# Merging a transformer block's preparation stage into its attention block

### Which function is being tuned?

```python
# x: (2, 1024, 512); 16 heads of 32; 64 experts, top 6; float32
mod = (_silu(L0_c) @ L0_wmod).reshape(L0_c.shape[0], 6, 1, -1)
sa, ca, ga, sb, cb, gb = (mod[:, 0], mod[:, 1], mod[:, 2], mod[:, 3], mod[:, 4], mod[:, 5])
ga = (2 * (ga >= 0) - 1) * jnp.maximum(jnp.abs(ga), 0.25)
gb = (2 * (gb >= 0) - 1) * jnp.maximum(jnp.abs(gb), 0.25)
h = _layernorm(x, axis=-1) * (1 + ca) + sa
x = x + ga * _L0_attn_ref(h, L0_attn_w_qkv, L0_attn_b_qkv, L0_attn_w_out, L0_attn_b_out)
h = _layernorm(x, axis=-1) * (1 + cb) + sb
x = x + gb * _L0_ffn_ref(h, ...)
```

### What does the change do?

There is one block instead of two: each engine's program of preparation now stands ahead of its program of attention, with no common end between them. The loads come in another order, with x in four groups; all six vector weights have a buffer of their own; x is normalized in place, group by group. The first two vectors and the first batch are prepared, then the first projections run, and the other four vectors and the second batch follow behind them. VectorE waits for the row copies before the first maximum of the scores (`lows`). The functions `vector`, `correct` and `keep_turned` stay as they were but for buffers and banks.

```diff
...
+        xs1 = [at(o * KB, f"xs1_{b}", [P, TB, D]) for b, o in enumerate((38, 94))]
+        wm = [at(o * KB, f"wm{n}", [P, KD, D]) for n, o in enumerate((54, 62, 126, 134, 142, 150))]
...
+        H_BANKS = 4
+        V_BANKS = (4, 5)
+        TURN_BANK = {0: 7, 1: 7, 2: 6}
+        N_ROWS = len(ROWS) * B * B
...
+                load_mod(0)
+                load_mod(1)
+                load_rows(0)
+                load_rows(1)
+                sp.dma_start(wg[:, :, :], wqkv[0].rearrange("p (a c) -> p a c", c=P)).then_inc(wg_in, 16)
+                sp.dma_start(bq[:, :, :], bqkv).then_inc(small_in, 16)
+                sp.dma_start(boT[:, :], bo).then_inc(small_in, 16)
+                load_rows(2)
+                load_rows(3)
+                for n in range(2, 6):
+                    load_mod(n)
+
+                def keep_mod_rows():
+                    for r, m in enumerate(ROWS):
+                        sp.wait_ge(mod_out, MODS.index(m) + 1)
+                        sp.wait_ge(mod_fix, FIXES[m])
+                        for b in range(B):
+                            for part in range(B):
+                                sp.dma_start(rowsB[part * HALF:(part + 1) * HALF, r, b, :],
+                                             mod_row[b * HALF:(b + 1) * HALF, m, :]).then_inc(rows_out, 16)
+                    sp.wait_ge(rows_out, 16 * N_ROWS)
...
                 lay_parts(sp, split_first[1], 0, 0, parts_first[0], SP_HEADS)
 
+                keep_mod_rows()
+                sp.wait_ge(const_v, 5)
+                sp.wait_ge(const_g, 7)
...
+                def turn_vector(n):
+                    m = MODS[n]
+                    pe.wait_ge(mod_out, n + 1)
+                    if FIXES[m]:
+                        pe.wait_ge(mod_fix, FIXES[m])
+                    if n == 1:
+                        pe.wait_ge(modT_out, n)
+                    elif n == 2:
+                        pe.wait_ge(p_free[1], emptied(0, NP - 1))
+                    for k in range(KD):
+                        last = nc.tensor.transpose(psum[:, TURN_BANK[n], k * P:(k + 1) * P], mod_row[:, m, k * P:(k + 1) * P],
+                                                   ident[:, :])
+                    last.then_inc(modT_mm, 1)
...
+                        if isinstance(r, int) and r == 0:
+                            pe.wait_ge(h_out, (n + 1) * KD)
...
+                vector(0)
+                vector(1)
+                turn_vector(0)
+                turn_vector(1)
+                turn_x(0)
+                turn_x(1)
+                pe.wait_ge(modT_out, 2)
                 for p in range(NP):
                     project(0, p, 0, 0, 1)
+                vector(2)
+                vector(3)
+                turn_x(2)
+                turn_x(3)
+                vector(4)
+                vector(5)
+                turn_vector(2)
+                pe.wait_ge(h_out, NGRP * KD)
+                pe.wait_ge(mod_out, 6)
+                pe.wait_ge(modT_out, 3)
                 for laid, heads in zip(parts_first, (SP_HEADS, POOL_HEADS)):
                     pe.wait_ge(laid, DMAS // HG * len(heads) * 16)
                 scores(0, 0, 0)
...
+                deviation_of(0)
+                keep_vector(0)
+                keep_vector(1)
+                deviation_of(1)
+                modulate(0)
+                modulate(1)
+                act.wait_ge(small_in, 32)
+                act.wait_ge(bqs_ready, 1)
                 for p in range(NP):
                     empty_proj(act, 0, 0, p, 0, 0)
+                deviation_of(2)
+                deviation_of(3)
+                keep_vector(2)
+                keep_vector(3)
+                modulate(2)
+                modulate(3)
+                keep_vector(4)
+                keep_vector(5)
                 exps(0, 0)
...
+                def moments(g):
+
+                    tiles = range(g * GT, (g + 1) * GT)
+                    row = slice(g * GT, (g + 1) * GT)
+                    dve.wait_ge(x_in[g], 16)
+                    for t in tiles:
+                        nc.vector.bn_stats(stats[:, t, :], xs1[g // HB][:, t % TB, :]).then_inc(ln_v, 1)
+                    dve.wait_ge(ln_v, g * N1 + GT)
+                    for t in tiles:
+                        nc.vector.bn_aggr(mv[:, t, :], stats[:, t, :]).then_inc(ln_v, 1)
+                    dve.wait_ge(ln_v, g * N1 + 2 * GT)
+                    nc.vector.tensor_scalar(var[:, row], mv[:, row, 1], EPS, None, ALU.add).then_inc(ln_var, 1)
+
+                def standardize(g):
+                    row = slice(g * GT, (g + 1) * GT)
+                    dve.wait_ge(ln_std, g + 1)
+                    nc.vector.reciprocal(rstd[:, row], std[:, row]).then_inc(ln_v, 1)
+                    dve.wait_ge(ln_v, g * N1 + N1)
+                    for t in range(g * GT, (g + 1) * GT):
+                        x_t = xs1[g // HB][:, t % TB, :]
+                        nc.vector.tensor_scalar(x_t, x_t, mv[:, t, 0:1], rstd[:, t:t + 1],
+                                                ALU.subtract, ALU.mult).then_inc(xn_ready, 1)
...
+                moments(0)
+                standardize(0)
+                moments(1)
+                standardize(1)
+                correct(1)
+                keep_turned(0)
+                keep_turned(1)
+                dve.wait_ge(small_in, 32)
+                nc.vector.tensor_scalar(bqs, bq[:, 0, :], -SCALE, None, ALU.mult).then_inc(bqs_ready, 1)
+                dve.wait_ge(bqs_ready, 1)
                 for p in range(NP):
                     empty_proj(dve, 1, 0, p, 0, 0)
                     if p < SPLITS:
                         split(dve, nc.vector, split_first, 0, p)
+                    if p == SPLITS - 1:
+                        moments(2)
+                standardize(2)
+                moments(3)
+                standardize(3)
+                correct(2)
+                keep_turned(2)
+                for n in range(3, 6):
+                    correct(n)
+                dve.wait_ge(const_g, 7)
+                dve.wait_ge(rows_out, 16 * N_ROWS)
                 lows(0, 0)
...
```

More of the change, by code:

```diff
@@ L132, in build @@
         wg = at(32 * KB, "wg", [P, KD * 3, P])
[L135 to L143, removed]
+        xs1 = [at(o * KB, f"xs1_{b}", [P, TB, D]) for b, o in enumerate((38, 94))]
+        wm = [at(o * KB, f"wm{n}", [P, KD, D]) for n, o in enumerate((54, 62, 126, 134, 142, 150))]
+        words1 = 4 * 1024
+        carve = Arena(at(110 * KB, "arena1a", [P, words1]), words1).carve
         mod_row = carve([P, 6, D])
@@ L146, in build @@
         twice_pos = carve([P, D])
-        xn = carve([P, NT, D])
+        words1 = 11 * 64
+        carve = Arena(at(188 * KB, "arena1b", [P, words1]), words1).carve
+        HALF = P // B
+        cs_wide = carve([P, KD, P])
+        cT = carve([P, KD, B])
+        cs = carve([P, KD, B])
         stats = carve([P, NT, 6])
@@ L155, in build @@
         small_in = sem("small_in")
-        x_in = [sem(f"x_in{n}") for n in range(B)]
-        wm_in = [sem(f"wm_in{n}") for n in range(WM_BUFS)]
+        x_in = [sem(f"x_in{n}") for n in range(NGRP)]
+        wm_in = [sem(f"wm_in{n}") for n in range(6)]
         const_v = sem("const_v")
@@ L182, in build @@
             FIXES[m] = max(FIXES.values(), default=0) + {CA: 1, CB: 1, GA: 4, GB: 4}.get(m, 0)
[L184 to L320, removed]
-                keep_vector(0)
-                keep_vector(1)
-                keep_vector(2)
-                modulate(0)
-                modulate(1)
-                keep_vector(3)
-                deviation(1)
-                keep_vector(4)
-                modulate(2)
-                modulate(3)
-                keep_vector(5)
-            @block.vector
-            def _(dve):
-                nc.vector.memset(ident[:, :], 0.0).then_inc(const_v, 1)
-                nc.vector.memset(ident_bf[:, :], 0.0).then_inc(const_v, 1)
-                nc.vector.memset(mask_bf[:, :], 0.0).then_inc(const_v, 1)
-                nc.vector.memset(ones_bf[:, :], 1.0).then_inc(const_v, 1)
-                nc.vector.memset(empty[:, :, 1], 0.0)
-                nc.vector.memset(zeros[:, :], 0.0).then_inc(const_v, 1)
-                dve.wait_ge(c_silu, 1)
-                for b in range(B):
-                    i_ = nc.vector.tensor_copy(cs_wide[:, :, b * HALF:(b + 1) * HALF],
-                                               cs[:, :, b:b + 1].broadcast_to([P, KD, HALF]))
-                i_.then_inc(wide_ready, 1)
-                def norm(b, done):
-                    tiles = range(b * TB, (b + 1) * TB)
-                    row = slice(b * TB, (b + 1) * TB)
-                    dve.wait_ge(x_in[b], 16)
-                    for t in tiles:
-                        nc.vector.bn_stats(stats[:, t, :], xs1[:, t, :]).then_inc(ln_v, 1)
-                    dve.wait_ge(ln_v, done + TB)
-                    for t in tiles:
-                        nc.vector.bn_aggr(mv[:, t, :], stats[:, t, :]).then_inc(ln_v, 1)
```

(149 more changed lines are left out.)

### What did one profiled run look like?

The page is one execution under the profiler, slowest core; times in us unless marked ns, Lnnn a source line. Parts: engine busy times, 40 slices in busy tenths (PEclk is TensorE's granted clock), DMA queues, the critical chain, the costliest instruction groups (busy, mean ns, idle before and its releaser), DMA issues.

```text
span 1487.8 us, 25434 instructions
## 1 busy us (share of the span) xinstructions
PE 1367.5 (92%) x8884; PEld 956.5 (64%) x8884; DVE 833.8 (56%) x1668; ACT 601.8 (40%) x1315; POOL 369.4 (25%) x332
## 2 busy tenths in 40 slices
PE   6779999998999999957899799999999999999897
PEld 3346565655566665545689777777777676676676
DVE  4336564665666574677666136646646655555552
ACT  2236564665656564622422123323323333323321
POOL 0010202020111100006726633233333333322231
PEclk9889999999999999987899999999999999999999
DMA  8344323250514224225340459989989989989952
GB/s 311 88 105 101 74 58 90 76 114 18 114 44 108 69 61 160 86 89 185 128 116 15 133 134 334 340 259 346 336 244 349 342 243 333 327 259 291 291 127 36
DMA packets 83432, 257.88 MB, mean 173 GB/s; under 512 B 14176, under 2 KB 14560, under 8 KB 73952
## 3 DMA queue, kind: packets, MB, share of 16 engines
q1 hardware_dynamic: 61840, 212.77, 43.7%
q0 software_dynamic: 21456, 43.35, 13.5%
HBM read 186.99 MB, written 33.98 MB: 149 GB/s over the span
## 4 chain that ended last, share of the span: by engine, by line
PE 46%; DMA 33%; issue 7%; DVE 5%; POOL 2%; ACT 1%; SPq 1%; POOLq 0%; DVEq 0%; ACTq 0%
DMA out<-arena,slot_tok 29%; PE psum L967 11%; PE psum L994 7%; PE psum L982 6%; PE psum L1007 5%; PE psum L1138 4%; PE psum L1051 4%; PE psum L1173 3%; DMA out<-arena 2%; PE psum L1133 2%; POOL slot_dram L898 2%; SPq L559 1%; PE psum L984 1%; PE psum L1071 1%; PE psum L1015 1%
## 5 line engine op out<-in xcount | busy, mean ns | idle before, releaser
L1133 PE MATMUL psum<-wbuf,arena 128*128 128x352 f32 x1024 | 325.1, 460 | 0.0
L1362 DVE TENSOR_REDUCE arena2b<-psum 128x1 f32<-128x128 f32 (+7 forms) x256 | 192.1, 753 | 170.7 <-PE psum L984 168.4
L1133 PEld LDWEIGHTS psum<-wbuf,arena 128*128 128x128 f32 x1024 | 189.8, 190 | 87.8 <-issue 0.9
L1211 ACT ACTIVATE arena2b<-psum,arena2b 128x128 f32<-128x128 f32 (+7 forms) x256 | 189.9, 742 | 122.1 <-DVE arena2b L1362 115.6
L1336 ACT ACTIVATE arena<-psum 128x352 f32<-128x352 f32 x96 | 44.6, 465 | 465.1 <-PE psum L1133 310.8
L1614 DVE TENSOR_TENSOR guT_lo<-psum,guT_hi 128x256 fp32r<-128x256 f32 x192 | 59.3, 351 | 263.9 <-ACT guT_hi L1328 263.6
L967 PE MATMUL psum<-hT,wg 128*128 128x512 f32 x384 | 187.6, 617 | 9.6 <-PEq L187 7.7
L936 POOL DMA_INDIRECT out<-arena,slot_tok x64 | 108.5, 1696 | 342.4 <-DMA out<-arena,slot_tok 277.1
L994 PE MATMUL psum<-ident,arena2b 128*128 128x128 f32 x1152 | 173.6, 276 | 3.5 <-DVE arena2b L535 1.9
L982 PE MATMUL psum<-ks,qs 128*128 128x512 f32 (+3 forms) x384 | 152.0, 454 | 17.4 <-DMA ks<-arena2a 7.2
L898 POOL DMA_INDIRECT slot_dram<-entry,dest_u x96 | 101.9, 1061 | 188.3 <-DVEq L103 159.7
(11 more groups left out here) (160 smaller groups left out, 2144.3 us busy)
## 6 DMA issues: line engine op xcount, KB each, us to landing
wbuf<-wgu SPq DMA_DIRECT2D x64, 1408.0 KB, 7.5
wbuf<-wd SPq DMA_DIRECT2D x64, 512.0 KB, 8.6
qs<-arena2a SPq DMA_DIRECT2D x124, 128.0 KB, 2.5
ks<-arena2a SPq DMA_DIRECT2D x124, 128.0 KB, 2.4
wbuf<-wd SPq DMA_DIRECT2D x64, 192.0 KB, 10.5
arena<-wmod SPq DMA_DIRECT2D x6, 1024.0 KB, 12.4
xs<-x SPq DMA_DIRECT2D x2, 2048.0 KB, 13.9
oT_dram<-arena2b SPq DMA_DIRECT2D x8, 512.0 KB, 3.1
```

The costliest lines, as they stand in the source:

```text
L1133: last = nc.tensor.matmul(psum[:, 2 + up, 0:F], xeT[m % 2][:, k, :], gu_of(wbuf[e % WB])[:, k, cols], start=(k == 0), stop=(k == KD - 1))
L1211: nc.scalar.activation(prob[:, n % 4, 0:w], s_bank(n)[:, 0:w], ACT.Exp, bias=low[:, i % 2, h:h + 1], scale=-1.0, accum_out=den[:, i % 2, h ...
L1362: nc.vector.tensor_reduce(low[:, i % 2, h:h + 1], s_bank(n)[:, 0:(i + 1) * P], AX_X, ALU.min)\
```

### How fast was the old version?

| what | value |
|---|---|
| time, median of 3 runs | 1483.31 us (1477.36 to 1491.8) |
| the profiled execution | 1489.98 us, span 1487.8 us |
| PE busy | 1367.5 us, 92% of the span |
| DVE busy | 833.8 us, 56% |
| ACT busy | 601.8 us, 40% |
| POOL busy | 369.4 us, 25% |

### What happened to the run time?

Faster: a run takes 0.57% less time than it did.

The changed kernel takes 1477.33 us (median of 20 runs, 1470.39 to 1482.92). The kernel before, run 20 times beside it, takes 1486.64 us. The ratio is 0.9943, with a 95% interval of 0.9925 to 0.996: a gain of 6 to 11 us. The profiled execution took 1482.92 us, its span 1481.0.

What follows compares the result with a forecast made beforehand. A chain from loads to VectorE's first maximum (87.23 us) was taken as the bound: 24 us won at the start, all but 3 or 4 given back, so 1483 - 4 = 1479 us, 1469 to 1488 in 8 cases of 10.

Steps and rivals of the forecast that it cites:

- The projections start near 30: Start of the stage, TensorE: earlier loads, then eight modulations (5.5 us), put the first projection at about 30, not 54.29.
- They end near 54, and the last turn near 73: TensorE: 23.5 us of projections, then transposes, end near 54; four vectors (14.4 us), second batch's transposes, last turn reach 73.
- The row copies hold the first maximum another 10 us: VectorE before the scores: corrections, then twelve row transfers, 8.22 us issuing, 2.3 landing; first maximum near 84, TensorE idle 10.
- The way to the other side: Second batch's standardizing and sqrt steps, queued behind emptying the projections, delay vectors and transposes another 8 us: 1488 us.
- the second half: TensorE between projections and scores: four vectors (14.4 us), second batch's transposes tied to 5.5 us modulation, last turn; ends at 73.

Runs made afterwards that it cites:

- run 20: Not a label: part of "run 20 times", said of the kernel before, with nothing changed; 1486.64 us.

### Why was the prediction right, and where its sizes were off?

The forecast was 1479 us, a gain of 4 us: the first projections would start 24 us earlier, and nearly all of it would be given back before VectorE's first maximum over the scores, the moment from which nothing is changed. The measured time is 1477.33 us, 0.9943 of the kernel before (0.9925 to 0.996, or 6 to 11 us). The mechanism held, the size was too small. That the time came within 2 us of the forecast is in part luck: the base was taken 3.3 us too low and the gain, 9.3 us between the two medians, was put at 4, and the two errors offset each other in part.

**The main cause.** The first maximum came 5.92 us earlier, at 81.31 in place of 87.23 us, and behind it attention took as long as before (556.3 and 556.1 us from the first maximum to the last). TensorE was busy 57.70 us in sum up to that moment (57.73 before); its idle time fell from 29.50 to 23.61, and that is the gain. The change removed the wait at the end of the old first block (7.7 us), the wait for the layout of q and k (7.2), and half of the wait for the first weights (13.4 to 6.6). It added a wait for the scale's correction (6.9) and one for the first maximum (9.9), which stood behind the twelve row copies. The early projections won nothing as long as the copies stood between them and the first maximum: with the old order of work inside the one block the projections started at 49.33 in place of 30.71 us, and the first maximum came at 80.22, the time at 1478.57. With the early projections kept and VectorE's wait for the copies moved away, it came at 73.24, so there they are worth 6.5 to 7 us. What the new order of loads is worth alone was not run.

**The merge is one way among several.** With two blocks and the order of before, but the row copies taken out of the first block's end, the first maximum came at 81.29 us, as in the changed kernel. The time of that kernel, 1480.75 us or 0.9968 of the one before (0.9937 to 0.9999), is less sure than its trace.

**Step by step.**

- *The projections start near 30.* They started at 30.71. Early weights and per-group loads did what was summed: the first vectors began at 6.64 us, the first group of x reached VectorE at 12.73. The idle 6.93 us between, while TensorE waited for VectorE to standardize the second group before it corrected the scale, were in the sum but not named.
- *They end near 54, and the last turn near 73.* They ended at 53.04 and 71.24. The sum took 23.5 us for the projections from a row of the kernel before that ran in part at half the clock; they took 20.77 us here, and the later start and the transposes behind them hid most of the difference. The four vectors and the second batch's transposes kept TensorE busy 18.18 of 18.20 us. That this serial work gave the gain back was shown by moving two of the vectors into the idle 6.93 us: the last turn came 8.28 us earlier and the first maximum 8.32.
- *The row copies hold the first maximum another 10 us.* From the last turn's end to the first maximum it was 10.07 us: 7.58 of issuing, the rest the correction and the last landing. TensorE idled 9.9 us there, as forecast (10), but not "as it did before": before, it idled 7.2 us at this place, for the layout of q and k. With VectorE's wait for the rows moved to their first use, hundreds of microseconds later, the first maximum came at 73.24 and the kernel took 1467.2 us, 0.9878 of the kernel before.
- *The way to the other side,* the second batch's normalization held up behind the projections, did not come: it ran under two of the vectors, and TensorE idled 0.02 us in that stretch.

**What was off.** The first maximum was put near 84 and came at 81.31; the 2.7 us are the projections' end (1 us too late), the second half (1 us too long) and the rows. The base was 1483.31 us, the median of three runs; twenty runs gave 1486.64. The trace accounts for 5.9 us, the lower end of the interval. Whether more was gained is not settled: single executions differ by up to 13 us in the part behind the last maximum, which the change does not touch.

The Trainium skill's page "DMA: Bandwidth & Descriptors", section "Rules for kernel authors", says to issue a transfer early, compute, and wait late on its semaphore. The trace agrees: moving the wait alone was worth 8.07 us of the first maximum. The same page of the Trainium skill, section "Issuing engines are not separate DMA queues", calls the sequencer's time to initiate a transfer "usually small relative to the DMA itself". Here it was not small: one issue took 0.63 us (7.58 / 12) beside a landing of 2.4, and twelve on one queue made 7.58 of the 10.07 us. That a second queue would have shortened this is not shown: the DMA engines, too, were busy for 0.94 of the time from 75 to 80 us.

### What carries over to other kernels?

When work is moved ahead, follow the one engine that does all of it in either order, and list its idle times before and after: each is found by name in the view of waits, and here their sum fell by the 5.9 us that were won. Its busy time is not fixed by the work alone: for the same vectors, transposes and projections it was between 54.92 us (two vectors in the gap) and 57.73 us (the kernel before) up to the first maximum, as the granted clock differed. Work that runs earlier pays only if nothing else holds what comes behind it: the early projections were worth nothing with the copies in the way, and 6.5 to 7 us without. A wait belongs in front of the first use of what it waits for. Small copies that no one needs yet can hold an engine for as long as a block's end did (7.4 us against 7.7).

### What did the runs show of the hardware?

In these traces a wait ahead of matmuls cost more than its length. After the idle 9.9 us of the changed kernel TensorE was granted half its clock, 1.2 GHz, from 80 to 85 us and for part of the next 5. With the wait for the copies moved it idled 2.43 us at that place, the clock stayed at 2.4 GHz, and by the sixth maximum 2.44 us more had been won than at the first. The same is seen earlier: behind the idle 6.93 us the granted clock was 0.50 from 24.18 to 29.00 us and the first batch's transposes took 5.82 us; with two vectors in that gap it was 1.00 from 24.82 to 29.29 us, they took 4.20, and the projections began 1.42 us earlier although TensorE had 7 us more to do ahead of them. The Trainium skill's page "TensorE: Matmul & The Clock Gate", section "What's actually happening", names these two levels and says that activity releases the throttle; these traces agree.
